# Last two slots in an order of their own, tile 0 searched in raw scores, and a reciprocal moved from VectorE to GpSimd

## The chip, the cores and the metric

The kernel runs on one core of a Trainium2 chip. The metric is the device time of one launch in microseconds. Engines are called as the profile calls them: PE (TensorE matmul), PEld (its weight loads), DVE (VectorE), ACT (ScalarE), POOL (GpSimd) and SP (SyncE, which only issues DMAs here).

## The reference

A block of two layers over x (4 x 1024 rows of 256), each behind a layernorm and added back to x through a gate. The first is cross-attention with 16 heads on 77 keys, of which each row and head keeps the 64 largest scores. The second is a recurrent cell: four time steps (the first axis of x), a state of 256 for each of 1024 rows, and an output that needs the state after the last step.

```python
x = x + tanh(g_xattn) * xattn(layernorm(x), ctx, ctx, mask, 64, ...)
#   scores = q k^T / sqrt(16); keep the 64 largest of 77; softmax; @ v; @ wo
x = x + tanh(g_ffn) * ffn(layernorm(x), ...)
#   step: ft = sigmoid(xt wf + c uf); it = sigmoid(xt wi + c ui); gt = tanh(xt wc + c uc); c = ft*c + it*gt
#   h = tanh(x wo + c_final uo + bo)       for all four steps
```

## The kernel before

The 4096 rows are 32 tiles of 128 rows (T = 32); two tiles make one of 16 recurrence blocks (IT = 16), and block k needs the state that block k - 4 left. The work is a hand-made software pipeline: every engine runs its own list `slot(i, u)` for t = 2i + u = 0 to 31, in which each engine does different stages of different tiles. Semaphores tie the lists together, and each engine executes its list strictly in order. In slot t:

- DVE (L664) searches tile t. It takes the 8 largest of the negated scores per head (`largest`, L655), replaces them (`take_out`, L661), takes the largest again and replaces 5 more; 13 of 77 are dropped. In the middle stand the layernorm statistics of tile t - 2 (L685, which wait for POOL's residual of that tile) and the row minimum of tile t + 1 (L696), near the end the reciprocal of the softmax sums of tile t - 1 (L711).
- POOL (L451) does `residual(t - 2)` (L442), with u = 0 the state update (L503, L461, L511), with u = 1 bias adds and first-layernorm terms; then the second layernorm's inverse deviation of tile t - 2 (L360 to L365, with a power by -0.5), `from_least(t + 1)` (L447, the minimum added to the scores, without which DVE can't begin slot t + 1), `divide(t - 1)` (L378, context times reciprocal), and with u = 0 `old_part_of` and `state_low` (L519 to L530), with u = 1 `input_gate` (L496).
- PE (L1308) does scores of t + 1, transposes and context of tile t - 1, the gate products of block i - 2, the transpose of `divide`'s result (L1379), then the projection (L1400).
- ACT copies, exponentiates and applies the gates. Its `ctxs` (L944) is what `divide` reads, its `attn` (L973) what `residual` reads.

Tile 0 is special: its minimum and its addition are done by DVE in three pieces (L612, L619) before slot 0. After slot 31 comes slot(16, 0) and then a tail written by hand: layernorm, gates and state of the last block, the output products with the final state (`out_state`), additions, tanh, and stores.

Of the kernel before, what the change touches and what calls it, by code (L numbers as in the profile page):

```python
# [37 lines left out]
P = 128  # L38
# [71 lines left out]
def there(t, n=T):  # L110

    return not isinstance(t, int) or 0 <= t < n
# [7 lines left out]
WARM = 9  # L120
# [11 lines left out]
def build(nc, x, ctxT, mask, w_attn, w_ffn, cols, brows, gates, out):  # L132
    x_rows = x.rearrange("b n d -> (b n) d")
    out_rows = out.rearrange("b n d -> (b n) d")
    with ExitStack() as stack:
# [32 lines left out]
        minus_half = sb("minus_half", [P, 1])  # L168
# [62 lines left out]
        warm_set, raw0_in, min0_in, kbd0_set = sem("warm_set"), sem("raw0_in"), sem("min0_in"), sem("kbd0_set")  # L231
        x_in, held = [sem(f"x_in{n}") for n in range(4)], sem("held")
# [31 lines left out]
        last_h_copied = sem("last_h_copied")  # L264
# [5 lines left out]
        def gate_bank(k, g):  # L270
            if own_banks(k):
                return s_ps[:, g]
            if isinstance(k, int) and k == IT - 1:
                return (g_ps[:], pt_ps[1][:], s_ps[:, 0])[g]
            return g_ps[:]

        def state_bank(j):
            return (g_ps[:], o_ps[:], s_ps[:, 2], s_ps[:, 1])[j]
# [40 lines left out]
        def _(pool):  # L319
# [4 lines left out]
            nc.gpsimd.memset(minus_half[:], -0.5).then_inc(pool_set, 1)  # L324
            nc.gpsimd.memset(first_row[:], 0.0).then_inc(row_set, 1)
            pool.wait_ge(row_set, 1)
            for a in range(3):
                nc.gpsimd.memset(first_row[ROW_TILE * a:ROW_TILE * a + 1], 1.0).then_inc(row_set, 1)
            pool.wait_ge(row_set, 4)
# [120 lines left out]

            def slot(i, u):  # L451
# [25 lines left out]
                if t == 1:  # L477
                    weights_low(range(4))
# [8 lines left out]
                if u == 0 and there(i - 2, IT) and not slot_is(i, IT):  # L487
                    old_part_of(i - 2)
# [78 lines left out]
            pipeline(pool, slot, FIRST, IT, BEGIN, END)  # L567
            bias_rows()
            slot(IT, 0)
            inverse_deviation(T - 1, mv2, ve2, rs2, nm2, ln2_var, ln2_eps, rs2_in, rstd2, yhat_in)  # L570

        @block.vector
        def _(dve):
# [41 lines left out]
            def from_least(n):  # L615

                a, h0, h1 = FIRST_PIECES[n]
                dve.wait_ge(min0_in, n + 1)
                return nc.vector.tensor_tensor(neg[:, 0, h0:h1], neg[:, 0, h0:h1],  # L619
                                               negmin[:, 0, h0:h1].rearrange("p (h o) -> p h o", o=1)  # L620
                                               .broadcast_to([P, h1 - h0, NK]), ALU.add)

# [17 lines left out]
            set_up_values(0)  # L640
# [3 lines left out]
            set_up_values(2)  # L644
# [19 lines left out]
            def slot(i, u):  # L664
                t = 2 * i + u
                if u == 0 and slot_is(i, IT):
                    state_low(0)
                if there(t):

                    hold(dve, held, neg_in, t + 1)  # L670
                    largest(top1, u, range(FIRST_HEADS))
                if there(t):
                    largest(top1, u, range(FIRST_HEADS, H)).then_inc(top1_in, 1)
# [19 lines left out]
                if there(t + 1):  # L693
                    s, v = t + 1, 1 - u
                    at_least(dve, raw_in, s)
                    nc.vector.tensor_reduce(negmin[:, v], neg[:, v], AX.X, ALU.min, negate=True  # L696
# [8 lines left out]
                if u == 0 and slot_is(i, IT):  # L705
                    for b in range(B):
                        add_state(0, b)
# [25 lines left out]
            def add_state(j, b):  # L733
# [4 lines left out]
                if k == IT - 1:  # L738
                    dve.wait_ge(last_h_copied, 1)
                else:  # L740
                    dve.wait_ge(gate_done, 4 * (k + 1))
# [23 lines left out]
            def twice_state(n):  # L765
# [3 lines left out]
                else:  # L769
# [12 lines left out]
            slot(IT, 0)  # L782


            finish(0, 0)
            finish(0, 1)
            dve.wait_ge(attn_ps, T)
# [10 lines left out]
            finish(0, 2)  # L798
            finish(0, 3)
            state_low(1)  # L800
            twice_old_part(0)
            dve.wait_ge(last_yTh_in, 1)
            nc.vector.tensor_tensor(last_yTl[:].rearrange("p k u n -> p (k u n)"), pt_ps[0][:],
                                    last_yTh[:].rearrange("p k u n -> p (k u n)").bitcast(F32), ALU.subtract
                                    ).then_inc(last_yTl_in, 1)
            twice_state(0)
            state_low(2)
            for b in range(B):
                add_state(1, b)
            for b in range(B):  # L810
                finish(1, b)
            for b in range(B - 1):
                add_state(2, b)
            twice_old_part(1)
            finish(2, 0)
            finish(2, 1)
            twice_state(1)
            state_low(3)
# [7 lines left out]
            add_state(3, 3)  # L826
# [4 lines left out]
        def _(act):  # L831
# [122 lines left out]
            def tanhs(j, bs):  # L954

                for b in bs:
                    k = IB * b + j
                    if k == IT - 2:
                        act.wait_ge(out_in_ps, 1)
                        h = state_bank(j)  # L960
                    else:
# [4 lines left out]
            def slot(i, u):  # L966
# [7 lines left out]
                if there(t - 1):  # L974
                    s, v = t - 1, 1 - u

                    at_least(act, kept_in, s + 1)
# [58 lines left out]
                if u == 0 and there(k, IT) and not slot_is(i, IT):  # L1036
                    at_least(act, state_in, IB + k)
                    gate(k, 0)
                if u == 0 and slot_is(i, IT):
                    tanhs(0, (0, 1))  # L1040
# [14 lines left out]
                if u == 0 and slot_is(i, IT):  # L1055
                    at_least(act, state_in, IB + k)
                    gate(k, 0)
# [11 lines left out]
                if u == 1 and slot_is(i, IT - 1):  # L1069
                    last_high(0)  # L1070
# [16 lines left out]
            def last_gate(g):  # L1087

                act.wait_ge(last_gate_ps, g + 1)
                for m in range(KD):  # L1090
# [4 lines left out]
                    else:  # L1095
# [4 lines left out]
            keys(0)  # L1100
            normalise(0)
            normalise(1)
            keys(1)
            turned(0)
            turned(1)
            act.wait_ge(row_come, 32)
# [6 lines left out]
            pipeline(act, slot, FIRST, IT, BEGIN, END)  # L1113
            slot(IT, 0)


            tanhs(0, (2, 3))
            last_high(1)
            act.wait_ge(yT_ps, IT - 1)
            act.wait_ge(rstd2, T)  # L1120
            nc.scalar.activation(yhat[:, 1:2], xres[:, T - 1:T, :], ACT.Identity, bias=nm2[:], scale=rs2[:]
                                 ).then_inc(yhat_in, 1)
            gate(IT - 2, 1)
            act.wait_ge(yT_ps, IT)
            nc.scalar.activation(last_yTh[:].rearrange("p k u n -> p (k u n)"), pt_ps[0][:], ACT.Copy
                                 ).then_inc(last_yTh_in, 1)
            gate(IT - 2, 2)
            last_high(2)
            tanhs(1, range(B))
            act.wait_ge(last_state_in, 1)  # L1130
            last_gate(0)
            tanhs(2, (0,))
            last_gate(1)
            tanhs(2, (1,))
            last_gate(2)
            tanhs(2, (2,))
            last_high(3)
            tanhs(2, (3,))
            act.wait_ge(out_in_ps, 2)
            nc.scalar.activation(hpre[:, IT - 1].rearrange("p u d -> p (u d)"), pt_ps[0][:], ACT.Copy  # L1140
                                 ).then_inc(last_h_copied, 1)
# [3 lines left out]
        def _(pe):  # L1145
# [8 lines left out]
            def keys():  # L1154

                pe.wait_ge(ctx_come, 32)
                for m in range(KD):
# [110 lines left out]
            def out_state(j):  # L1268
# [6 lines left out]
                elif j == 1:  # L1275
                    pe.wait_ge(last_x2_in, 1)
                    pe.wait_ge(ctxT_in, T)
                else:
                    pe.wait_ge(gate_done, 4 * (IT - 2) + 5 - j)
                mm(state_bank(j)[:], first_row[0:3 * ROW_TILE],  # L1280
                   bo_rows[0:3 * ROW_TILE].rearrange("p (o d) -> p o d", o=1).broadcast_to([3 * ROW_TILE, 2, D]),
                   start=True, stop=True)
                for uu in range(2):
                    last = products(state_bank(j)[:, uu * D:(uu + 1) * D],
# [3 lines left out]
                last.then_inc(u_ps, 1)  # L1288
# [19 lines left out]
            def slot(i, u):  # L1308
# [7 lines left out]
                if u == 0 and slot_is(i, IT):  # L1316
                    out_state(0)
# [27 lines left out]
                if there(t - 1):  # L1345
                    s, v = t - 1, 1 - u
                    b = i // IB if u == 1 else (i - 1) // IB

                    at_least(pe, ctxs_in, s)
                    if u == 1:  # L1350
                        at_least(pe, q_in, i + 2, IT)
                    else:
                        at_least(pe, gate_done, 4 * k)
                    for c in range(KC):
                        h0, nh = chunk_heads(c)
                        if c % 4 == 0:
                            at_least(pe, probT_in, 3 * s + c // 4 + 1)
# [136 lines left out]
```

## Time and profile before

| what | value |
|---|---|
| median of 3 runs | 492.38 us (488.94 to 492.59) |
| the profiled execution | 490.56 us, of which the span is 488.8 us |
| granted PE clock over the span | 0.952 |
| busy | DVE 94%, PE 93%, ACT 68%, POOL 66% |

The span runs from the first to the last instruction; 1.76 us of the execution's time lie around it. A timeline row gives start, duration, engine, line, operation, output and inputs, and in brackets the idle time before it and what ended it. Matmul rows overlap, and a busy PE need not be at its peak.

### The profile page before, as it was taken

What the parts mean: (1) busy time and instruction counts of PE and PEld (TensorE: products, weight loads), DVE (VectorE), ACT (ScalarE), POOL (GpSimd) and SP (SyncE); (2) the same over time, 40 slices, a digit from 0 to 9 for tenths busy, and PEclk for the clock granted to TensorE, in tenths of its full rate; (3) what the DMA queues carried; (4) which work ended last, traced back from release to release, by engine and by line L of the source; (5) the groups of instructions that cost most, each with busy time, mean ns of one, the idle gap of its engine ahead of it and who ended that gap; (6) DMA issues with size and microseconds to landing.
All of it is one profiled execution on the core that took longest, in us unless ns stands there. A gap on an engine that the chain in (4) does not pass through costs nothing.

```text
span 488.8 us, 12157 instructions
## 1 busy us (share of the span) xinstructions
PE 453.0 (93%) x3273; PEld 392.7 (80%) x3273; DVE 459.3 (94%) x3350; ACT 332.6 (68%) x752; POOL 324.6 (66%) x440
## 2 busy tenths in 40 slices
PE   7888859999999999999999999999999999889891
PEld 4555648888888898989889888888888989789891
DVE  4799999999999999999999999999999999985695
ACT  3585657777768778676877777777667575645553
POOL 5978555867676858585867767687868584828200
PEclk9955978999999999999999999999999999979997
DMA  8920000000000000000000000000000000000234
GB/s 276 299 91 1 2 1 1 2 2 2 1 2 2 2 2 1 2 2 2 1 3 2 2 1 2 2 3 1 1 2 2 1 1 2 1 1 2 89 115 142
DMA packets 12883, 13.06 MB, mean 27 GB/s; under 512 B 1168, under 2 KB 12688, under 8 KB 12816
## 3 DMA queue, kind: packets, MB, share of 16 engines
q1 hardware_dynamic: 12384, 12.25, 7.9%
q8 instruction: 26, 0.43, 0.4%
q14 instruction: 41, 0.34, 0.2%
q10 hardware_dynamic: 432, 0.05, 0.1%
HBM read 8.10 MB, written 4.19 MB: 25 GB/s over the span
## 4 chain that ended last, share of the span: by engine, by line
DVE 80%; PE 11%; issue 3%; POOL 2%; ACT 1%; DMA 1%; SPq 0%; POOLq 0%; ACTq 0%; DVEq 0%
DVE top L655 26%; DVE neg L661 21%; DVE kept L661 20%; DVE negmin L696 8%; PE g_ps L1248 2%; PE s_ps L1248 2%; DVE st L685 2%; PE c_ps L1358 1%; DVE rden L711 1%; DMA hpre<-w_attn_dram 1%; PE s_ps L1303 1%; PE pt_ps L1210 1%; PE pt_ps L1248 1%; PE o_ps L1400 1%; DVE xres L749 1%
## 5 line engine op out<-in xcount | busy, mean ns | idle before, releaser
L655 DVE MAX8 top<-neg 128x8 f32<-128x77 f32 x1024 | 151.0, 241 | 0.1
L661 DVE MATCH_REPLACE8 neg<-top,neg 128x77 f32<-128x77 f32 x512 | 108.2, 230 | 0.0
L661 DVE MATCH_REPLACE8 kept<-top,neg 128x77 f32<-128x77 f32 x512 | 107.6, 242 | 0.0
L447 POOL TENSOR_TENSOR neg<-neg,negmin 128x1232 f32<-128x1232 f32 x31 | 69.7, 2249 | 37.0 <-DVE negmin L696 36.9
L1358 PE MATMUL c_ps<-vbd,probT 128*128 128x51 f32 (+2 forms) x640 | 77.1, 278 | 0.0
L1358 PEld LDWEIGHTS c_ps<-vbd,probT 128*128 128x128 f32 (+1 forms) x640 | 76.0, 196 | 0.4
L913 ACT ACTIVATE probT<-pt_ps,escale 128x512 f32<-128x512 f32 x64 | 44.3, 696 | 35.4 <-PE pt_ps L1210 35.4
L1210 PE MATMUL pt_ps<-ident,kept 128*128 128x128 f32 x320 | 49.0, 285 | 9.1 <-ACT kept L978 7.2
L1303 PE MATMUL s_ps<-kbd,qT 64*128 64x154 f32 (+2 forms) x320 | 56.7, 407 | 0.0
L442 POOL TENSOR_TENSOR xres<-xres,attn 128x256 f32<-128x256 f32 x31 | 22.8, 735 | 45.0 <-ACT attn L973 44.2
L1303 PEld LDWEIGHTS s_ps<-kbd,qT 64*128 64x128 f32 (+1 forms) x320 | 34.5, 197 | 20.4 <-issue 15.5
L661 DVE MATCH_VALUE_LOAD kept<-top,neg 128x8 f32 x512 | 49.2, 96 | 0.0
L1210 PEld LDWEIGHTS pt_ps<-ident,kept 128*128 128x128 f32 x320 | 35.3, 142 | 16.7 <-ACT kept L978 11.2
L661 DVE MATCH_VALUE_LOAD neg<-top,neg 128x8 f32 x512 | 44.1, 86 | 1.0
L696 DVE TENSOR_REDUCE negmin<-neg 128x16 f32<-128x1232 f32 x31 | 44.5, 1436 | 0.0
L978 ACT ACTIVATE kept<-kept 128x1232 f32<-128x1232 f32 x32 | 39.1, 1223 | 0.8 <-DVE kept L661 0.8
L1248 PE MATMUL g_ps<-state_h,wfh 128*128 128x256 f32 x172 | 39.4, 311 | 0.0
L1400 PE MATMUL o_ps<-wa,ctxnT 128*128 128x256 f32 x128 | 36.7, 411 | 1.7 <-ACT ctxnT L1051 1.5
L1051 ACT ACTIVATE ctxnT<-o_ps 128x256 f32<-128x256 f32 x32 | 12.3, 383 | 37.2 <-PE o_ps L1379 37.2
L1248 PE MATMUL g_ps<-state_h,wfl 128*128 128x256 f32 x172 | 35.0, 285 | 0.0
L1248 PE MATMUL g_ps<-yTl,wfh 128*128 128x256 f32 x168 | 34.9, 289 | 0.0
L1248 PE MATMUL g_ps<-state_l,wfh 128*128 128x256 f32 x172 | 34.8, 284 | 0.0
(233 smaller groups left out, 1171.4 us busy)
## 6 DMA issues: line engine op xcount, KB each, us to landing
xres<-x_dram SPq DMA_DIRECT2D x16, 256.0 KB, 5.0
out_dram<-xres SPq DMA_DIRECT2D x16, 256.0 KB, 2.2
hpre<-w_ffn_dram SPq DMA_DIRECT2D x1, 2048.0 KB, 12.3
hpre<-w_attn_dram SPq DMA_DIRECT2D x2, 256.0 KB, 4.9
brow<-brows_dram SPq DMA_DIRECT2D x1, 384.0 KB, 6.0
hpre<-ctxT_dram SPq DMA_DIRECT2D x1, 308.0 KB, 3.5
wa<-w_attn_dram SPq DMA_DIRECT2D x1, 256.0 KB, 5.4
wa<-w_attn_dram SPq DMA_DIRECT2D x8, 32.0 KB, 5.4
```

The source lines that it names most:

```text
L442: nc.gpsimd.tensor_tensor(xres[:, s], xres[:, s], attn[:], ALU.add).then_inc(x2_in, 1)
L447: nc.gpsimd.tensor_tensor(neg[:, v], neg[:, v], negmin[:, v].rearrange("p (h o) -> p h o", o=1) .broadcast_to([P, H, NK]), ALU.add).then_i ...
L655: done = nc.vector.max(top[:, h], neg[:, u, h])
L661: done = nc.vector.match_replace(dst[:, u, h], top[:, h], neg[:, u, h], -BIG)
L696: nc.vector.tensor_reduce(negmin[:, v], neg[:, v], AX.X, ALU.min, negate=True).then_inc(min_in, 1)
L913: nc.scalar.activation(probT[:, v, 4 * g:4 * g + 4].rearrange("p c n -> p (c n)"), bank[:], ACT.Exp, scale=escale[:, bass.ds(b, 1)]).then_ ...
L978: nc.scalar.activation(kept[:, v], kept[:, v], ACT.Abs).then_inc(mag_in, 1)
L1210: last = nc.tensor.transpose(pt_ps[(u + g) % 2][0:rows(c), (c % 4) * P:(c % 4 + 1) * P], kept[:, 1 - u].rearrange("p h n -> p (h n)") [:, ...
L1248: last = mm(dst, a, b, start=start and n == 0, stop=stop and n == len(terms) - 1, **checks)
L1303: last = mm(s_ps[:, a, o * NK:(o + n) * NK], qT[r0:r1, m, v], kbd[r0:r1, (i + 1) // IB, c:c + n, :].rearrange("p h n -> p (h n)"), start=F ...
L1358: last = mm(c_ps[:, h0 * (DH + 1):(h0 + nh) * (DH + 1)], probT[0:rows(c), v, c], vbd[0:rows(c), bass.ds(b, 1), c, 0:nh * (DH + 1)] .rearra ...
L1400: last = mm(o_ps[:, D:2 * D], ctxnT[:, v, m], wa[:, 1, m, :], start=(m == 0), stop=(m == KD - 1))
```

## The change

Three things. First, the reciprocal leaves DVE: POOL takes it as a power by -1 (128 x 16) right before the multiplication in `divide`. Second, tile 0 is searched in its raw scores; its minimum is added by POOL to the result instead (`first_from_least`), ahead of ACT's absolute value. DVE's three additions go, its value set-up moves behind the first maxima, and the start-up order of PE and ACT changes (keys in two halves, three quarters of the value products behind the first scores, 13 warm-up matmuls for 9, two of the eight weight subtractions one slot later). Third, slots 31 and 32 of POOL, ACT and PE and the tail of DVE are written out by hand, with gate products split into an old part (state) and a new part (input), other banks, and the last block's output summed on PE (a second `out_state(3, pt_ps[0])`) instead of by DVE.

```diff
             def divide(s, v):
                 at_least(pool, ctxT_ps, s - 1)
+                at_least(pool, ctxn_in, s)
+                pool.wait_ge(ctxs_in, s + 1)
+                nc.gpsimd.tensor_tensor(rden[:], ctxs[:].rearrange("p (h d) -> p h d", d=DH + 1)[:, :, DH],
+                                        minus_one[:].broadcast_to([P, H]), ALU.pow).then_inc(rden_in, 1)
                 pool.wait_ge(rden_in, s + 1)
                 nc.gpsimd.tensor_tensor(ctxn[:, v].rearrange("p (h d) -> p h d", d=DH),
...
+            def first_from_least():
+                pool.wait_ge(kept_in, 1)
+                pool.wait_ge(min0_in, 3)
+                nc.gpsimd.tensor_tensor(kept[:, 0], kept[:, 0],
+                                        negmin[:, 0].rearrange("p (h o) -> p h o", o=1)
+                                        .broadcast_to([P, H, NK]), ALU.add).then_inc(kept0_in, 1)
...
                 if t == 1:
+                    first_from_least()
                     weights_low(range(4))
...
-                if t == 1:
-                    weights_low(range(4, 8))
+                if t in (1, 2):
+                    weights_low(range(2 * t + 2, 2 * t + 4))
...
-                if there(t - 1):
-                    at_least(dve, ctxs_in, t)
-                    at_least(dve, ctxn_in, t - 1)
-                    nc.vector.reciprocal(rden[:], ctxs[:].rearrange("p (h d) -> p h d", d=DH + 1)[:, :, DH]
-                                         ).then_inc(rden_in, 1)
...
-            least(0)
-            least(1)
-            from_least(0)
-            least(2)
-            from_least(1)
-            from_least(2).then_inc(neg_in, 1)
...
+                if t == 0:
+                    for n, (a, h0, h1) in enumerate(FIRST_PIECES):
+                        least(n)
+                        done = largest(top1, 0, range(h0, h1))
+                    done.then_inc(top1_in, 1)
+                    set_up_values(0)
+                    set_up_values(2)
...
+            slot(IT - 1, 0)
+            residual(T - 3)
+            deviation(T - 3)
             bias_rows()
...
+            divide(T - 2, 0)
+            input_gate(IT - 3)
+            input_part_of(IT - 3)
+            new_state(IT - 3)
+            state_low(IT - 1)
+            residual(T - 2)
+            deviation(T - 2)
+            divide(T - 1, 1)
+            deviation(T - 1)
...
-            add_state(3, 3)
...
-            out_state(3)
+            out_state(3).then_inc(u_ps, 1)
+            out_state(3, pt_ps[0]).then_inc(last_u_ps, 1)
```

## Rows read from the trace of the kernel before

**Rows 1.** The page: busy time by engine, and the chain that ended last.
```profile
PE 453.0 (93%) x3273; PEld 392.7 (80%) x3273; DVE 459.3 (94%) x3350; ACT 332.6 (68%) x752; POOL 324.6 (66%) x440
DVE 80%; PE 11%; issue 3%; POOL 2%; ACT 1%; DMA 1%; SPq 0%; POOLq 0%; ACTq 0%; DVEq 0%
```

**Rows 2.** Windows, two slots: length, busy us of PE, PEld, DVE, ACT, POOL, clock.
```profile
250.29:276.58 26.29, 26.03 (x202) 23.20 (x202) 26.22 (x206) 20.00 (x47) 19.52 (x26) 1.00 0.00 1
```

**Rows 3.** Timeline of DVE: the statistics in slot 2 and in slot 30.
```profile
49.98 0.42 DVE L685 BATCH_NORM_STATS2 st<-xres 128x6 f32<-128x256 f32 x1
...
418.27 0.42 DVE L685 BATCH_NORM_STATS2 st<-xres 128x6 f32<-128x256 f32 x1
```

**Rows 4.** Timeline of POOL over two slots, from residual to residual.
```profile
258.18 0.75 POOL L442 TENSOR_TENSOR xres<-xres,attn 128x256 f32<-128x256 f32 x1 [2.69 <-ACT attn L973]
...
264.07 0.23 POOL L419 TENSOR_SCALAR nm<-mv 128x2 f32<-128x2 f32 x1
...
267.43 0.62 POOL L378 TENSOR_TENSOR ctxn<-ctxs,rden 128x256 f32<-128x256 f32 x1 [0.23 <-DVE rden L711]
...
271.35 0.73 POOL L442 TENSOR_TENSOR xres<-xres,attn 128x256 f32<-128x256 f32 x1
...
278.09 2.25 POOL L447 TENSOR_TENSOR neg<-neg,negmin 128x1232 f32<-128x1232 f32 x1 [1.93 <-DVE negmin L696]
280.57 0.62 POOL L378 TENSOR_TENSOR ctxn<-ctxs,rden 128x256 f32<-128x256 f32 x1 [0.23 <-DVE rden L711]
...
284.48 0.74 POOL L442 TENSOR_TENSOR xres<-xres,attn 128x256 f32<-128x256 f32 x1 [2.71 <-ACT attn L973]
```

**Rows 5.** Timeline of PE: the transposes of the divided context, one per slot.
```profile
255.32 0.39 PE L1379 MATMUL o_ps<-ident,ctxn 128*128 128x128 f32 x2
...
268.59 0.38 PE L1379 MATMUL o_ps<-ident,ctxn 128*128 128x128 f32 x2
```

**Rows 6.** POOL's powers (L363, L428, L408) and a multiplication (L431); group rows, one timeline row.
```profile
L363 POOL TENSOR_TENSOR rs<-ve,minus_half 128x1 f32<-128x1 f32 x32 | 18.1, 565 | 2.7
L428 POOL TENSOR_TENSOR rs<-ve,minus_half 128x2 f32<-128x2 f32 x11 | 7.9, 722 | 0.9
...
L431 POOL TENSOR_TENSOR nm<-nm,rs 128x2 f32<-128x2 f32 x11 | 2.1, 195 | 0.9
...
18.52 1.04 POOL L408 TENSOR_TENSOR rs<-ve,minus_half 128x4 f32<-128x4 f32 x1
```

**Rows 7.** Timeline of DVE in one slot: statistics, then the next tile's minimum.
```profile
260.55 0.42 DVE L685 BATCH_NORM_STATS2 st<-xres 128x6 f32<-128x256 f32 x1
...
263.43 1.43 DVE L696 TENSOR_REDUCE negmin<-neg 128x16 f32<-128x1232 f32 x1
```

**Rows 8.** Timeline of ACT: the context copied for the division.
```profile
265.61 0.40 ACT L944 ACTIVATE ctxs<-c_ps 128x272 f32<-128x272 f32 x1 [1.03 <-PE c_ps L1358]
```

**Rows 9.** The chain in order of time, where PE waited for POOL's division.
```profile
425.16 0.63 POOL ctxn L378
425.79 0.14 issue
425.92 0.42 PE o_ps L1379 x2
```

**Rows 10.** The start: PE's warm-up and value products (timeline), DVE's additions (group).
```profile
1.25 4.02 PE L1152 MATMUL c_ps<-warm 128*128 128x512 bf16 x9 [1.25 <-DVE warm L623]
...
13.30 1.89 PE L1168 MATMUL g_ps<-hpre 128*77 128x256 f32 x8
...
L619 DVE TENSOR_TENSOR neg<-neg,negmin 128x462 f32<-128x462 f32 (+1 forms) x3 | 1.7, 580 | 0.0
```

**Rows 11.** The end, timeline of DVE: a reciprocal of slot 31.
```profile
439.12 0.25 DVE L711 RECIPROCAL rden<-ctxs 128x16 f32<-128x16 f32 x1 [2.34 <-ACT ctxs L944]
```

**Rows 12.** Windows, columns as in rows 2, two with PE pauses and one after.
```profile
54.00:57.00 3.00, 2.45 (x16) 2.19 (x16) 3.00 (x24) 1.89 (x5) 2.46 (x2) 1.00 0.00 0
...
424.00:425.00 1.00, 0.28 (x3) 0.07 (x1) 1.00 (x10) 0.92 (x3) 0.92 (x1) 1.00 0.00 0
...
429.00:430.00 1.00, 0.26 (x1) 0.27 (x2) 1.00 (x9) 0.68 (x1) 0.63 (x1) 0.50 0.00 0
```

More of the change, by code:

```diff
@@ L665, in slot @@
                 t = 2 * i + u
[L666 to L673, printed above, removed]
+                if t == 0:
[5 more added lines that the diff above has]
+                    set_up_values(2)
+                elif there(t):
+                    at_least(dve, neg_in, t)
+                    largest(top1, u, range(H)).then_inc(top1_in, 1)
                 if AHEAD <= t + AHEAD < ON_ACT:
@@ new lines, in _ @@
+            context(T - 2)
+            gate(IT - 3, 2)
+            turned_context(T - 2, 0)
+            state_high(IT - 1)
+            magnitudes(T - 1, 1)
+            attention(T - 2)
+            gate(IT - 3, 3)
+            exps(IT, 0, (0, 1))
+            last_high(1)
+            exps(IT, 0, (2,))
+            act.wait_ge(state_in, IB + IT - 2)
+            gate(IT - 2, 0)
+            second_norm(T - 2, 0)
+            context(T - 1)
+            tanhs(0, (0, 1))
+            turned_context(T - 1, 1)
@@ L1287, in out_state, with bias_row, old_products @@
                                     skip_group_check=True)
-                last.then_inc(u_ps, 1)
+                return last
+            def bias_row(dst):
+                mm(dst, first_row[0:3 * ROW_TILE],
+                   bo_rows[0:3 * ROW_TILE].rearrange("p (o d) -> p o d", o=1).broadcast_to([3 * ROW_TILE, 2, D]),
+                   start=True, stop=True)
+            def old_products(k, g, chunks=range(KD)):
+                for m in chunks:
+                    done = products(gate_bank(k, g)[:, m * 2 * P:(m + 1) * 2 * P], of_state(k, g, m),
+                                    start=(m == 0), stop=False, skip_group_check=True)
+                return done
@@ L1345, in slot @@
                 if there(t - 1):
[L1346 to L1357, printed above, removed]
-                        last = mm(c_ps[:, h0 * (DH + 1):(h0 + nh) * (DH + 1)], probT[0:rows(c), v, c],
-                                  vbd[0:rows(c), bass.ds(b, 1), c, 0:nh * (DH + 1)]
-                                  .rearrange("p b n -> p (b n)"),
-                                  start=(c == 0), stop=(c == KC - 1), skip_group_check=True)
-                    last.then_inc(ctx_ps, 1)
+                    context(i, u)
                 if there(k, IT):
@@ L1394, in slot @@
                 if there(t - 1):
-                    s, v = t - 1, 1 - u
-                    at_least(pe, ctxT_in, s + 1)
-                    if s == 0:
-                        pe.wait_ge(wo_come, 16 * H // 2)
-                    for m in range(KD):
-                        last = mm(o_ps[:, D:2 * D], ctxnT[:, v, m], wa[:, 1, m, :], start=(m == 0),
-                                  stop=(m == KD - 1))
-                    last.then_inc(attn_ps, 1)
+                    project(t - 1, 1 - u)
+                if u == 0 and slot_is(i, IT - 1):
+                    gate(k, 1, (1,))
                 if u == 1 and there(k, IT):
@@ L1441, in _ @@
-            for g in range(3):
-                for m in range(KD):
-                    done = products(gate_bank(last_k, g)[:, m * 2 * P:(m + 1) * 2 * P],
-                                    of_state(last_k, g, m), start=(m == 0), stop=False,
-                                    skip_group_check=True)
-            done.then_inc(last_parts, 1)
-            out_state(2)
+            pipeline(pe, slot, FIRST + 1, IT - 1, BEGIN, END)
+            slot(IT - 1, 0)
+            before, last_k = IT - 2, IT - 1
@@ new lines, in _ @@
+            pe.wait_ge(mag_in, T - 1)
+            transposes(T - 2, 1, (0,))
+            pe.wait_ge(raw_in, T - 1)
+            pe.wait_ge(state_l_in, IT - 1)
+            old_products(before, 0)
+            transposes(T - 2, 1, (1, 2))
+            old_products(before, 1)
+            pe.wait_ge(probT_in, 3 * (T - 2) + 2)
+            turn_yhat(before)
+            context(IT - 1, 1)
+            pe.wait_ge(gate_done, 4 * (IT - 3) + 2)
+            gate(IT - 3, 2, (0, 1))
+            turn_context(T - 2, 0)
@@ new lines, in _ @@
+            old_products(before, 2)
+            project(T - 2, 0)
+            pe.wait_ge(ctxs_in, T - 1)
+            out_input(c_ps, yTh, yTl).then_inc(gate_ps, 1)
+            pe.wait_ge(mag_in, T)
+            pe.wait_ge(yT_in, IT - 1)
+            transposes(T - 1, 0, (0, 1))
+            out_state(0).then_inc(u_ps, 1)
+            transposes(T - 1, 0, (2,))
+            pe.wait_ge(yTl_in, IT - 1)
+            new_products(before, 0, last_yTh, last_yTl).then_inc(gate_ps, 1)
+            context(IT, 0)
@@ L1448, in _ @@
+            pe.wait_ge(ctxT_in, T)
+            old_products(last_k, 1)
+            pe.wait_ge(gate_done, 4 * before + 1)
+            old_products(last_k, 2).then_inc(last_parts, 1)
             pe.wait_ge(last_yTh_in, 1)
             pe.wait_ge(last_yTl_in, 1)
[L1450 to L1454 removed]
+            new_products(last_k, 0, yTh, yTl).then_inc(last_gate_ps, 1)
```

273 lines of the change are left out of this document (164 added, 109 removed).

## The prediction

> **What bounds the kernel now.** I read the page first: DVE is busy for 94% of the span and PE for 93%, and the chain that ended last runs through DVE for 80% of its length [rows 1]. The reader is to see two nearly full engines, of which DVE sets the pace. The windows over two slots of the middle say how full: in 26.29 us DVE works 26.22 and PE 26.03, ACT 20.00 and POOL 19.52 [rows 2]. So POOL has 6.8 us of room in two slots, by its sum. DVE's timeline gives the pitch: from the statistics in slot 2 to those in slot 30 are 368.29 us, 13.15 us for each of 28 slots [rows 3].
>
> A sum of busy time is not room, though: what matters is where POOL's work stands in order. In POOL's timeline it waits 2.69 us for ACT's attn before the residual of an even slot, and 1.93 us for DVE's minimum in an odd one; the division follows `from_least` in each slot [rows 4]. PE reaches the transposes of the divided context 13.27 and 13.02 us apart (268.59 - 255.32, and 255.32 + 26.29 - 268.59), with its other work packed between them [rows 5]. So PE, too, has little room for a later division.
>
> **The power on POOL, the edit that decides.** Removed: one reciprocal of 0.25 us per slot on DVE [rows 11]; it may overlap its neighbours, so it is worth 0 to 0.25 us a slot. Added: one power of 128x16 on POOL per slot, ahead of the division. The trace has powers of one, two and four elements per partition: 565, 722 and 1040 ns [rows 6]. That is a line, 157 ns for the second element and 159 for each of the next two; extended to 16 it gives 0.565 + 15 x 0.16 = 2.96 us. Below it is bounded by the four-element row, 1.04 us, if the rest were to run for nothing; above, by a tenth over the line, 3.3 us. I take 2.96: three rows lie on the line, and the exponent is the only thing that differs.
>
> The Trainium skill (GPSIMD Engine Reference, section 3.1, elementwise accounting) has GpSimd about half as fast as VectorE on an elementwise operation. By it the moved reciprocal would be an estimated 0.5 us, and the change would be free; a plain multiplication of POOL takes 195 ns on two elements where the power takes 722 [rows 6], so the trace does not put a power under that rule. What would follow from it is the rival "cheap power" below.
>
> Who waits: the power waits for `ctxs`, which ACT ends at 266.01 [rows 8], before `from_least` ends, so that wait costs nothing. Queued behind it on POOL are the division, `old_part_of` and `state_low` or `input_gate`, and the residual; for the division waits PE (transposes, projection, then the next scores), for the residual DVE's statistics. I follow POOL around two slots, each step as it would stand with nothing idle that need not be.
>
> Even slot, from the start of the residual: work without a pause to the end of L419 (264.07 + 0.23 - 258.18), 6.12 us [rows 4]. DVE's minimum would be there earlier: residual 0.75, a step of 0.1 (estimated from the 0.14 us between POOL's end and PE's start [rows 9]), then 263.43 + 1.43 - 260.55 = 4.31 from the statistics to the end of the minimum [rows 7], 5.2 in all. Then `from_least` 2.25 and 0.05, the power 2.96 and 0.1, and from the division to the next residual 271.35 - 267.43 = 3.92 [rows 4]. Sum 15.4 us.
>
> Odd slot: here the minimum is later than POOL's own work, 0.73 + 0.1 + 4.31 + 0.05 = 5.2 us. Then 2.3 and 3.06, the division 0.62, and the path through PE and ACT back to the residual: 284.48 - 281.19 = 3.29 before [rows 4], of which a PE that is already waiting saves some (it starts 0.14 us after the division [rows 9], in place of 0.42), 3.1. Sum 14.3 us.
>
> Together 29.7 us where 26.29 were: POOL's loop takes the pace from DVE, 14.84 us a slot in place of 13.15, and DVE then stands at its statistics. Over 28 slots that is 28 x 1.69 = +47.3 us. By the bounds of the power: at 1.04 the loop is 25.9 and DVE keeps the pace; at 3.3 it is 30.4, +57 us. The power may cost up to (26.29 - 23.8) / 2 = about 1.25 us before POOL becomes the bound. The reciprocals that DVE loses give nothing while DVE waits.
>
> **Tile 0 and the start.** DVE loses 1.7 us of additions ahead of its first maxima, and PE's value products, 1.89 us for a half, stand behind the first scores [rows 10]; together 0 to 3.6 us. Four more warm-up matmuls of 0.45 us (4.02 / 9) end near 7 us and may take back half a microsecond. `first_from_least` puts a full-tile addition of about 2.25 us (that of `from_least` [rows 4]) between tile 0's search and its context, and the power puts 2.96 on top, so the residual that DVE's statistics of slot 2 need comes no earlier. I take 0 for the start with a slow power and -2.5 with a cheap one. The moved weight subtractions are the same work on POOL, hidden in slots that have no gates yet; without that cover they would join the loop once.
>
> **The tail.** In slot 31 DVE waited 2.34 us for the sums of tile 30 before its reciprocal [rows 11]; that wait goes from DVE. Splitting the gate products lets PE do the old halves early. Against it the last two divisions each stand 2.96 - 0.25 = 2.7 us later on the path that ends the kernel, 5.4 us, because PE's transposes and everything of the last layernorm wait for them; their cover would be the old gate products, and those are only a part. Bounds: -5 (twice the wait) to +5.4. I take 0 with a slow power and -4 with a cheap one.
>
> **The sum.** The profiled execution is 490.56 us, span 488.8. 490.56 + 47.3 = 537.9; this execution lies 1.8 us under the median of 492.38, so against the median 539.7: 540 us. Its own range: the power 2.7 to 3.3 (-15 to +10), start and tail (-7 to +5): 520 to 556.
>
> **The rivals.**
>
> *Cheap power*, ending on the other side: the 16 elements cost under about 1.25 us, because the loop overlaps elements or a power by -1 has a shorter way. For it: only one row has more than two elements, and none has this exponent. Against it: the three rows show no gain from two to four. DVE would keep the pace, and the gains count: 32 reciprocals of 0 to 0.25, half of it 4 us; start 2.5, tail 4. 492.4 - 10.5 = 482 us, 474 to 489. It decides from 1.25 us down.
>
> *Half-cheap power*, 1.3 to 2.6 us: at 1.8 the loop is 27.4, +0.53 a slot, +15, less some 6 at the ends: about 501, between 488 and 520.
>
> *A slow PE clock on top.* With 14.84 us a slot and 13.15 of PE work, PE stands about 1.7 us at the transposes in each slot. After a pause of that sort at 424 us (busy 0.28 of 1 us) and further ones behind it, the granted clock was 0.50, that is 1.2 GHz, at 429; but at 54 to 57 us PE was busy for 2.45 of 3 us and kept 1.00, that is 2.4 GHz [rows 12]. The new pauses are one tenth of a slot, nearer to the second row. If it falls, and some 4 us of work in every other slot take twice as long, that is 2 us a slot on average, of which the pause itself covers 1.2 to 1.5: 0.5 to 0.8 us more a slot, +14 to +22, 554 to 566 us.
>
> **Chances.** Forecast 0.57, slow clock on top 0.16, half-cheap 0.10, cheap 0.17. The time is the forecast's, 540. The range leaves out the cheap power and the lower part of the half-cheap one, 0.2 together: 505 to 575. About 1% (5 us) is what a measurement of this kernel can tell from no change. Faster by over 1%: the cheap case and a sliver of the next, 0.18; within 1%: 0.03; slower: 0.79.
>
> **What would show it.** The group of the power on POOL: near 2960 ns, or under 1250. The pitch of DVE's statistics: 14.8 us, or 13.0. New waits of DVE at L685 for POOL's residual, 1.5 to 2.5 us a slot, and of PE at the transposes for POOL's division; POOL waiting no more for the minimum in even slots; POOL's busy share from 66% to some 78%. In the tail, one wait less for DVE, and a longer way from ctxs to the division. The prediction is wrong if the power is cheap, if DVE keeps its pace in spite of a 3 us power (then POOL's order has slack that I have not seen), or if the granted clock leaves 1.0 in the middle.

## The result, and the profile after

The changed kernel takes 545.76 us (543.28 to 547.87, 4 runs) where the kernel before it took 492.49 on the same chip (488.94 to 493.46, 4 runs): 1.109 times as long [1.102, 1.117]. The profiled execution is one of 547.11 us with a span of 545.4, 56.6 more than before.

The page after, busy time by engine, the granted clock in 40 slices, and the chain that ended last, to be held against [rows 1]:

```profile
PE 467.0 (86%) x3290; PEld 398.1 (73%) x3290; DVE 456.0 (84%) x3314; ACT 333.1 (61%) x751; POOL 418.8 (77%) x474
...
PEclk9956869999989898999999999999999999979898
...
POOL 43%; PE 28%; ACT 11%; issue 11%; DVE 5%; DMA 1%; SPq 0%; POOLq 0%; ACTq 0%; DVEq 0%
```

DVE, which made up 80% of the chain, is down to 5%; POOL has 43%, and its busy share rose from 66% to 77%. The groups of the power and of `from_least` (busy us and mean ns, then idle time ahead of them):

```profile
L381 POOL TENSOR_TENSOR rden<-ctxs,minus_one 128x16 f32<-128x16 f32 x32 | 93.4, 2918 | 14.5 <-ACT ctxs L968 14.5
L453 POOL TENSOR_TENSOR neg<-neg,negmin 128x1232 f32<-128x1232 f32 x31 | 69.8, 2250 | 10.3 <-DVE negmin L719 10.3
```

The power takes 2918 ns: more than the addition over 1232 elements, and twelve times the 0.25 us that DVE's reciprocal of the same 16 took [rows 11]. The Trainium skill (GPSIMD Engine Reference, section 3.1) has an elementwise addition take 1.96 times as long on GpSimd as on VectorE. The trace does not agree with that for this operation: its factor is twelve.

DVE's statistics, slots 2 and 30, to be held against [rows 3], and the waits that are new (total, times, longest):

```profile
50.66 0.43 DVE L706 BATCH_NORM_STATS2 st<-xres 128x6 f32<-128x256 f32 x1 [3.40 <-POOL xres L448]
...
470.26 0.43 DVE L706 BATCH_NORM_STATS2 st<-xres 128x6 f32<-128x256 f32 x1 [1.36 <-POOL xres L448]
```

```profile
PE o_ps L1406 <- POOL ctxn L384: 58.3, 32, 6.3
DVE st L706 <- POOL xres L448: 58.3, 30, 4.4
```

28 slots take 419.60 us, 14.99 each. DVE stands about 2 us in each slot for POOL's residual, PE about as long for the division.

Two slots of POOL's timeline, to be held against [rows 4]:

```profile
262.69 0.73 POOL L448 TENSOR_TENSOR xres<-xres,attn 128x256 f32<-128x256 f32 x1 [2.73 <-ACT attn L1000]
...
268.67 2.25 POOL L453 TENSOR_TENSOR neg<-neg,negmin 128x1232 f32<-128x1232 f32 x1
270.88 2.92 POOL L381 TENSOR_TENSOR rden<-ctxs,minus_one 128x16 f32<-128x16 f32 x1
273.88 0.62 POOL L384 TENSOR_TENSOR ctxn<-ctxs,rden 128x256 f32<-128x256 f32 x1
...
277.62 0.73 POOL L448 TENSOR_TENSOR xres<-xres,attn 128x256 f32<-128x256 f32 x1
...
282.79 2.25 POOL L453 TENSOR_TENSOR neg<-neg,negmin 128x1232 f32<-128x1232 f32 x1 [0.35 <-DVE negmin L719]
285.46 2.91 POOL L381 TENSOR_TENSOR rden<-ctxs,minus_one 128x16 f32<-128x16 f32 x1 [0.41 <-ACT ctxs L968]
...
292.10 0.74 POOL L448 TENSOR_TENSOR xres<-xres,attn 128x256 f32<-128x256 f32 x1 [2.44 <-ACT attn L1000]
```

The even slot is 277.62 - 262.69 = 14.93 us, the odd one 14.48. In the even slot nothing but POOL's own list stands between the residual and the next residual; in the odd slot POOL waits 0.41 us for `ctxs`, which comes back in the experiments.

### The profile page after: what moved, and what is told of

It is laid out like the page before. It is cut to its first block, busy times and chain, and to the rows that moved or that the text cites. A ratio compares the mean times of both kernels' runs of the same rounds, so it can differ in the third digit from the quotient of the medians.

```text
span 545.4 us, 12154 instructions
## 1 busy us (share of the span) xinstructions
PE 467.0 (86%) x3290; PEld 398.1 (73%) x3290; DVE 456.0 (84%) x3314; ACT 333.1 (61%) x751; POOL 418.8 (77%) x474
## 4 chain that ended last, share of the span: by engine, by line
POOL 43%; PE 28%; ACT 11%; issue 11%; DVE 5%; DMA 1%; SPq 0%; POOLq 0%; ACTq 0%; DVEq 0%
POOL rden L381 17%; PE g_ps L1319 8%; PE o_ps L1416 6%; POOL neg L453 5%; POOL ctxn L384 4%; PE pt_ps L1281 4%; POOL state L526 3%; POOL gate_in L518 3%; PE o_ps L1406 2%; ACT kept L1008 2%; POOL xres L448 2%; PE c_ps L1395 2%; PE pt_ps L1327 2%; PE s_ps L1433 2%; POOL rs L365 2%
## 5 line engine op out<-in xcount | busy, mean ns | idle before, releaser
L381 POOL TENSOR_TENSOR rden<-ctxs,minus_one 128x16 f32<-128x16 f32 x32 | 93.4, 2918 | 14.5 <-ACT ctxs L968 14.5
L1406 PE MATMUL o_ps<-ident,ctxn 128*128 128x128 f32 x64 | 14.1, 305 | 58.3 <-POOL ctxn L384 58.3
L706 DVE BATCH_NORM_STATS2 st<-xres 128x6 f32<-128x256 f32 x30 | 12.8, 428 | 58.3 <-POOL xres L448 58.3
L937 ACT ACTIVATE probT<-pt_ps,escale 128x512 f32<-128x512 f32 x64 | 44.3, 697 | 28.3 <-PE pt_ps L1281 28.2
L1433 PE MATMUL s_ps<-kbd,qT 64*128 64x154 f32 (+2 forms) x320 | 59.9, 423 | 0.0
L1406 PEld LDWEIGHTS o_ps<-ident,ctxn 128*128 128x128 f32 x64 | 6.8, 148 | 66.9 <-issue 62.5
L1433 PEld LDWEIGHTS s_ps<-kbd,qT 64*128 64x128 f32 (+1 forms) x320 | 36.5, 206 | 22.5 <-issue 17.4
L680 DVE MATCH_VALUE_LOAD kept<-top,neg 128x8 f32 x512 | 47.1, 92 | 0.0
L680 DVE MATCH_VALUE_LOAD neg<-top,neg 128x8 f32 x512 | 42.9, 84 | 1.0
L1416 PE MATMUL o_ps<-wa,ctxnT 128*128 128x256 f32 x128 | 40.4, 445 | 0.2 <-ACT ctxnT L1079 0.2
```

The source lines that it names most:

```text
L381: nc.gpsimd.tensor_tensor(rden[:], ctxs[:].rearrange("p (h d) -> p h d", d=DH + 1)[:, :, DH], minus_one[:].broadcast_to([P, H]), ALU.pow). ...
L680: done = nc.vector.match_replace(dst[:, u, h], top[:, h], neg[:, u, h], -BIG)
L937: nc.scalar.activation(probT[:, v, 4 * g:4 * g + 4].rearrange("p c n -> p (c n)"), bank[:], ACT.Exp, scale=escale[:, bass.ds(b, 1)]).then_ ...
L1416: last = mm(o_ps[:, D:2 * D], ctxnT[:, v, m], wa[:, 1, m, :], start=(m == 0), stop=(m == KD - 1))
L1433: last = mm(s_ps[:, a, o * NK:(o + n) * NK], qT[r0:r1, m, v], kbd[r0:r1, (i + 1) // IB, c:c + n, :].rearrange("p h n -> p (h n)"), start=F ...
```

## The experiments

**The reciprocal back on DVE, the other two parts kept.**

```diff
-                nc.gpsimd.tensor_tensor(rden[:], ..., minus_one[:].broadcast_to([P, H]), ALU.pow).then_inc(rden_in, 1)
+                if there(t - 1):
+                    reciprocal(t - 1)      # DVE, where it stood; the last one behind twice_old_part(0)
```

> The changed kernel with the reciprocal back on DVE, as before, all else of the change kept. Theory (POOL's loop with the power sets the pace): DVE's statistics come every 13.15 us again, no wait of DVE for POOL's residual, and what is left are the gains of start and tail: 480 to 488 us. Rival (the other two parts of the change, or PE's lower clock, slow the kernel): over 500 us, with a pitch over 13.5 us.

It takes 482.16 us (482.08 to 482.32) against 490.13: 0.982 times as long [0.978, 0.987], so it beats both kernels. The same two statistics, with no wait left in front of them:

```profile
48.68 0.41 DVE L709 BATCH_NORM_STATS2 st<-xres 128x6 f32<-128x256 f32 x1
...
416.95 0.42 DVE L709 BATCH_NORM_STATS2 st<-xres 128x6 f32<-128x256 f32 x1
```

The pitch is 13.15 us again, as in [rows 3]. The power costs all that was lost, and hides a gain of about 8 us in the other parts: the start is 1.3 us shorter, and from the statistics of slot 30 to the end it is 480.5 - 416.95 = 63.5 us instead of 488.8 - 418.27 = 70.5.

**The power alone, on the kernel before.** (The reverse edit on the other kernel: DVE's reciprocal out, the four lines of the power into `divide`.)

> The kernel before with nothing but the power moved to POOL. Theory: the 28 slots cost 51 us as in the changed kernel and the two last powers up to 5 us in the tail: 540 to 550 us, pitch 15.0 us. Rival (much of the loss belongs to the hand-written slots and the new start): 510 to 525 us.

Missed: it takes 556.16 us, 1.135 times as long [1.128, 1.141], 6 us over the upper end of the expectation. The pitch, 14.93 us, is that of the changed kernel: 49.7 us in 28 slots. Of the rest, 2.3 us lie ahead of slot 2 and 11.3 at the end, 552.0 - 470.21 = 81.8 us from slot 30 on, where before had 70.5. Over that end, up to where PE has no more work, the granted clock was 0.88, against 0.93 in the changed kernel. Whether the order of before suffers more from late divisions or from the clock is not told apart.

**A power over fewer heads: length or handover?**

```diff
-                nc.gpsimd.tensor_tensor(rden[:], ...[:, :, DH], minus_one[:].broadcast_to([P, H]), ALU.pow)
+                nc.gpsimd.tensor_tensor(rden[:, 0:4], ...[:, 0:4, DH], minus_one[:].broadcast_to([P, 4]), ALU.pow)
```

> The changed kernel with the power taken of the first 4 of 16 heads; the other heads are divided by a constant, so this part of the result is left out. The power should last 1.04 us, as the row of four elements did before. Theory: the loop over two slots falls by 2 x 1.88 us to 25.7, under DVE's 26.3, so DVE keeps the pace again: pitch 13.0 to 13.2 us, 478 to 490 us. Rival (not the length of the power but the wait and the handover on POOL cost the time): over 515 us.

> The changed kernel with the power over 8 of the 16 heads; the other 8 are divided by a constant, so that part of the softmax is left out. Theory (the power costs by the element, a line through the 1025 ns of 4 and the 2918 ns of 16; and POOL's loop takes the pace only where it is longer than DVE's 13.05 us a slot): the power is 1.66 us, the loop 14.1 + 13.0 = 27.1 us, pitch 13.5, and with 484.15 us for 4 heads the time is 492 to 500 us. Rival (there is slack in the order, and 8 heads are still hidden): 483 to 488 us. Other rival (the cost is in steps or rises faster than the line): a power of 1.9 us or more, 501 us and more.

Their groups, 4 heads and then 8:

```profile
L382 POOL TENSOR_TENSOR rden<-ctxs,minus_one 128x4 f32<-128x4 f32 x32 | 32.8, 1025 | 11.9 <-ACT ctxs L969 11.9
```

```profile
L382 POOL TENSOR_TENSOR rden<-ctxs,minus_one 128x8 f32<-128x8 f32 x32 | 52.9, 1653 | 11.1 <-ACT ctxs L969 10.9
```

With 4 heads it takes 484.15 us (one run), with most slots at 13.05; with 8 heads 498.46 us (497.43 to 499.11), 1.014 times as long as before [1.008, 1.020], pitch (428.07 - 49.21) / 28 = 13.53. In the 28 slots the handover to POOL costs nothing; the length does, and by the element: 157 ns from 4 to 8 and 158 from 8 to 16. (At the end something more is lost: with 4 heads 482.3 - 415.91 = 66.4 us from slot 30 on, 2.9 more than with the reciprocal on DVE, of which two powers of 1.03 us in place of 0.25 make 1.6.) The 8-head loop is 2 x 13.53 = 27.06 us, and a pair at DVE's own pace 26.1, so by this estimate the power begins to cost at 1.65 - (27.06 - 26.1) / 2 = about 1.17 us.

**The power twice in a row.**

```diff
+                for again in range(2):
                     ... the same power ...
-                pool.wait_ge(rden_in, s + 1)
+                    pool.wait_ge(rden_in, 2 * s + again + 1)
```

> The changed kernel with the power taken twice, one after the other, with the same result. Theory: the whole second power (2.92 us and 0.1) stands in the loop in every slot: pitch 15.0 + 3.0 = 18.0 us, time 545 + 28 x 3.0 + 6 in the tail = 630 to 640 us. Rival (POOL's power only reveals a PE that is short of time, so part of a second power hides in it): under 610 us.

Missed: 694.87 us (one run), and a pitch of (606.36 - 53.38) / 28 = 19.75 us, 4.76 more for a power of 2.91. PE now stands some 5 us per slot at the transposes. Windows of two adjacent stretches (columns as in [rows 2]):

```profile
300.00:304.00 4.00, 0.39 (x2) 0.00 (x0) 3.84 (x31) 0.08 (x1) 3.84 (x3) 1.00 0.00 0
304.00:308.00 4.00, 3.27 (x11) 2.31 (x12) 0.00 (x0) 1.11 (x3) 3.66 (x4) 0.51 0.00 0
```

After the pause PE works on at 0.51, that is 1.2 GHz, and all that waits for it is late a second time. The same is to be seen in the changed kernel, in part of it:

```profile
148.00:152.00 4.00, 2.45 (x15) 1.50 (x14) 3.97 (x33) 1.64 (x6) 3.84 (x4) 1.00 0.00 2
152.00:156.00 4.00, 4.00 (x14) 2.35 (x14) 1.79 (x15) 2.37 (x5) 3.64 (x5) 0.57 0.01 2
164.00:168.00 4.00, 2.52 (x21) 1.96 (x21) 3.97 (x33) 1.35 (x7) 3.13 (x3) 1.00 0.01 2
168.00:172.00 4.00, 4.00 (x29) 3.19 (x27) 1.73 (x15) 3.23 (x7) 2.24 (x3) 1.00 0.00 0
```

From 140 to 263 us the clock falls after every second pause, and eight slots there take 15.3 to 15.8 us. Whether the clock makes them long or only goes with them is what the next two kernels tell.

**PE kept busy through its pause.**

```diff
                 at_least(pe, attn_in, s)
+                for n in range(FILL):      # 12; with the power twice, 36
+                    mm(o_ps[:, D:2 * D], warm[:, 0:P], warm[:, 0:D], start=True, stop=True)
                 at_least(pe, ctxn_in, s + 1)
```

> The changed kernel, with 12 small bf16 products (128x128 by 128x256, about 0.11 us each at the full clock) put into PE's list ahead of its wait for the divided context, so that PE works through its pause of 1.5 to 1.7 us there. Their result is overwritten. Theory (between 140 and 263 us of the changed kernel the pauses let the granted clock fall to 0.50 once every second slot, and the eight slots of 15.3 to 15.8 us come from that): the long slots go, the pitch of DVE's statistics is 14.6 to 14.8 us throughout, the granted clock over the span is above 0.97, and the time is 538 to 542 us. Rival (the long slots have another cause, the clock only follows them): the time stays at 544 to 549 us and the long slots stay. Third case: the small products stand in the way of the transposes, 550 us and more.

> The kernel with the power taken twice, with 36 of the same small products ahead of PE's wait for the divided context, where it pauses some 5 us. Theory (a second power costs its own length of 2.92 us and a step of about 0.1, and what e4_power_twice lost beyond that, some 2 us a slot, came from the granted clock at 0.50 after each pause): the pitch falls from 20.0 us to 17.7 to 18.2, the granted clock over the span rises from 0.85 to above 0.95, and the time is 625 to 645 us. Rival (the second power costs more than its length on POOL itself, or delays another engine): pitch 19.5 to 20.5, 685 to 700 us.

The first takes 535.58 us (535.27 to 538.7), 10.2 less than the changed kernel and under the 538 that I had expected at the least, for work that is thrown away; the second 630.72 us (630.62 to 630.82), 64 less than without it. The same windows as above, PE filled:

```profile
148.00:152.00 4.00, 3.86 (x27) 2.50 (x24) 3.41 (x27) 1.24 (x4) 3.84 (x5) 1.00 0.00 0
152.00:156.00 4.00, 3.48 (x30) 3.12 (x30) 2.75 (x25) 3.46 (x6) 3.69 (x7) 1.00 0.01 2
```

And the clock in 40 slices: one power and PE filled; the power twice; the power twice and PE filled:

```profile
PEclk9958879999999999999999999999999999999998
```

```profile
PEclk9857688888889988889988888998889988989989
```

```profile
PEclk9858979999999999999999999999999999999998
```

DVE's statistics of slots 2 and 30, one power and PE filled:

```profile
49.72 0.43 DVE L707 BATCH_NORM_STATS2 st<-xres 128x6 f32<-128x256 f32 x1 [2.21 <-POOL xres L449]
...
462.26 0.43 DVE L707 BATCH_NORM_STATS2 st<-xres 128x6 f32<-128x256 f32 x1 [1.23 <-POOL xres L449]
```

The long slots are gone. One power gives mostly slots of 14.36 and 15.08 us in turn, (462.26 - 49.72) / 28 = 14.73; two give 17.70. The second power then costs 2.97 us a slot, its length and a step, and the clock 19.75 - 17.70 = 2.05 us a slot in the kernel with two. The clock was the cause of the long slots. Two more pairs of kernels, further down, say the same: the 28 slots take 424.1 and 423.3 us unfilled, 412.1 and 412.5 filled.

**POOL's order: a step moved out of the even slot.**

```diff
-                if u == 0 and there(i - 1, IT):
+                if u == 0 and slot_is(i, IT - 1):
                     state_low(i - 1)
                 if u == 1 and there(i - 2, IT):
                     input_gate(i - 2)
+                if u == 1 and there(i - 1, IT):
+                    state_low(i - 1)
```

> The changed kernel with POOL's state_low (one subtraction of about 1.3 us) moved from the end of the even slot, where the residual stands right behind it, to the end of the odd slot, where POOL waits 2.4 us for ACT's attn anyway. Theory (POOL's list is a chain: in an odd slot it runs over the minimum and over PE and ACT's attn, in an even one over POOL's own work, so a step moved from the full place to the empty one shortens the pair of slots): the even slot loses 0.6 to 0.9 us and the odd one nothing, the pitch falls from 14.99 to 14.4 to 14.7, and the time is 530 to 538 us. Rival (the pair is held by a sum, PE's work with its pauses or POOL's, and the wait only moves): pitch 14.9 to 15.1, 543 to 549 us.

> The two edits together: the small products in PE's pause (e5_pe_filled) and state_low at the end of the odd slot (e7_state_low_later), so that the granted clock no longer blurs what the order is worth. Theory (the order is worth 0.4 us a slot and in e7_state_low_later the clock took it back): even slots of 14.4 and odd of 14.3 us, pitch 14.3 to 14.5, 522 to 530 us against the 535.6 of e5_pe_filled. Rival (the pair is held elsewhere, by ACT and PE on the way from the division to attn, and the freed step only becomes a longer wait for attn): pitch 14.6 to 14.8, 533 to 538 us.

No gain: 547.41 us (544.79 to 548.3) without the filling, and with it 534.96 (534.0 to 535.21) against 535.58. The slots become 14.60 and 14.85 us; their sum stays 29.45. My theory of the order falls. POOL's odd slot in the filled kernel, state_low moved:

```profile
270.27 0.74 POOL L449 TENSOR_TENSOR xres<-xres,attn 128x256 f32<-128x256 f32 x1 [0.93 <-ACT attn L1003]
...
278.29 2.91 POOL L382 TENSOR_TENSOR rden<-ctxs,minus_one 128x16 f32<-128x16 f32 x1 [0.58 <-ACT ctxs L971]
```

The residual is earlier, but the power then waits 0.58 us for `ctxs`. The chain in order of time shows by which way; here the changed kernel, one odd slot, from division to division (start, us, what):

```profile
273.88 0.63 POOL ctxn L384
...
274.65 0.43 PE o_ps L1406 x2
...
275.16 0.39 ACT ctxnT L1079
...
275.59 1.15 PE o_ps L1416 x4
...
276.82 0.07 ACT attn L1000
...
277.19 1.23 ACT kept L1008
...
279.13 2.85 PE g_ps L1319 x24
...
284.89 0.41 ACT ctxs L968
...
285.46 2.92 POOL rden L381
...
288.45 0.63 POOL ctxn L384
```

It doesn't go through POOL's list: it runs from the division through PE and ACT's `attn` and `kept` to the context of the next tile, and back to the power, 288.45 - 273.88 = 14.57 us. In the segment behind it, the chain is on POOL's list only from the residual at 292.10 to the division, and state_low stands behind that division. It isn't on the chain in either segment, so to move it frees nothing.

**The last two reciprocals back on DVE.**

```diff
+                if s < T - 2:
                     ... wait for ctxs, power ...
+            # DVE: reciprocal(T - 2) in slot 31, reciprocal(T - 1) behind twice_old_part(0)
```

> The changed kernel with the reciprocals of the last two tiles back on DVE, as the kernel before had them; those of tiles 0 to 29 remain powers on POOL. Theory (each of the two last powers stands on the path that ends the kernel for its length less that of a reciprocal, 2.92 - 0.25 = 2.67 us): 5.3 us less in the stretch from the statistics of slot 30 to the end, 75.1 to about 69.8 us, and 538.5 to 542 us in all. Rival one (the old gate products cover the late division, and the 4.6 us that the tail grew by have another cause): 544 to 548 us. Rival two (what PE loses in the tail grows by waits behind the power, or by the clock): 8 us less or more, 533 to 538 us.

> The small products in PE's pause (e5_pe_filled) and the reciprocals of the last two tiles on DVE (e8_tail_division), so that the clock doesn't blur what the last two powers cost. From the statistics of slot 30 to the end e1_division_back takes 63.5 us, e5_pe_filled 71.3 and the changed kernel 75.1. Theory (two slots at the slower pace, 2 x 1.6 = 3.2 us, and the two powers on the path to the end, 4 to 5.3 us, make the difference of e5_pe_filled; the rest of the changed kernel's tail is clock): the stretch is 66 to 67.5 us and the time 530.5 to 532.5 us, 3.5 to 5 us under e5_pe_filled. Rival (the last powers are covered, the tail grows by the pace alone): 534.5 to 537 us.

Without the filling it takes 541.34 us (537.07 to 543.31), 4.4 less than the changed kernel and as expected; but its profiled execution has 540.4 - 473.34 = 67.1 us from slot 30 on, where the changed kernel has 75.1 and the filled one 533.6 - 462.26 = 71.3. That is 8.0 less than the changed kernel, more than the 5.3 of the two powers. With the filling 534.73 us (532.88 to 536.07), and 69.4 us in that stretch: by the medians hardly a gain. That run doesn't tell the theories apart, because the small products stand in the way there. PE at the last division, both edits together:

```profile
501.22 1.48 PE L1417 MATMUL o_ps<-warm 128*128 128x256 bf16 x12
502.54 0.38 PE L1420 MATMUL o_ps<-ident,ctxn 128*128 128x128 f32 x2
```

POOL's division had ended at 501.29, so the transposes came 1.2 us late. I should have left the products out of the last two tiles. The last powers do cost time, then. How much, the clock in this stretch tells. Windows from the statistics of slot 30 to where PE has no more work: the changed kernel; state_low moved; the last two reciprocals on DVE (all three without the filling):

```profile
470.26:540.00 69.74, 59.16 (x443) 56.00 (x441) 47.73 (x221) 36.26 (x74) 34.33 (x39) 0.93 0.13 43
...
474.08:540.00 65.92, 55.18 (x443) 52.40 (x441) 47.53 (x220) 36.13 (x74) 34.38 (x39) 1.00 0.14 45
...
473.34:536.00 62.66, 54.96 (x443) 52.37 (x441) 50.44 (x224) 36.79 (x76) 29.30 (x37) 1.00 0.16 52
```

The kernel with state_low moved has both last powers on POOL, and at a clock of 1.00 its stretch takes 545.6 - 474.08 = 71.5 us, as long as with the filling. Against 67.1 the two powers cost about 4.4 us at the full clock. The other 3.6 of the 8.0 are the changed kernel's clock.

**Tile 0's additions back on DVE, on the first experiment's kernel.**

```diff
-                    first_from_least()                              # POOL, slot 1
-                        least(n)
-                        done = largest(top1, 0, range(h0, h1))      # DVE, per piece
+                    least(0); least(1); from_first(0); least(2); from_first(1); from_first(2)
+                    largest(top1, 0, range(H))                      # all after the additions
```

> e1_division_back with tile 0's three additions back on DVE ahead of its first maxima, and POOL's first_from_least gone. Theory (the additions, 0.47 and 1.18 us in the rows of the kernel before, stand on the path of the start): 1.0 to 1.8 us more, 483.2 to 484.0 us. Rival (DVE waits in slot 1 or 2 for something else, POOL's part of the set-up or the residual, and the additions are covered): 481.5 to 482.6 us.

It takes 483.36 us (482.84 to 483.74), 1.2 more than with the search in raw scores, and the statistics of slot 2 begin 1.16 us later:

```profile
49.84 0.41 DVE L720 BATCH_NORM_STATS2 st<-xres 128x6 f32<-128x256 f32 x1
```

So tile 0 is worth about 1.2 us, nearly all of the start's gain; the two kernels ran on two chips, and one trace of each was read, so the size is not firmer than that. The other 7 us are in the last two slots and the tail.

## Why the prediction was right, and where not

Where the time went, by the statistics of slots 2 and 30 (us):

| kernel | to slot 2 | 28 slots | slot 30 to the end | span |
|---|---|---|---|---|
| before | 49.98 | 368.29 | 70.5 | 488.8 |
| changed | 50.66 | 419.60 | 75.1 | 545.4 |
| changed, PE filled | 49.72 | 412.54 | 71.3 | 533.6 |
| changed, reciprocal on DVE | 48.68 | 368.27 | 63.5 | 480.5 |

**The power's price** held: 2.96 us from the line through three rows, 2.92 measured, and the 4- and 8-head kernels lie on the line too. Its range did not: a power of 2.7 us would have taken off 28 x 0.26 = 7 us, not the 15 that I put down.

**POOL takes the pace** held: forecast 29.7 us for two slots, 29.41 measured in the pair shown, where the clock stays up. The even slot was 0.5 shorter than forecast (14.93 for 15.4) and the odd one 0.2 longer (14.48 for 14.3), so part of the agreement is luck. The new waits of DVE and PE stand where they were named, and the break-even of 1.25 us was about 1.17.

**"The power waits for `ctxs`, so that wait costs nothing"** failed in odd slots. At the pace of before `ctxs` came ahead of `from_least`'s end; at the new one PE starts a tile's work only after the late division, and `ctxs` is late with it. My odd slot went over DVE's minimum (14.3 us); the chain went over PE and ACT (14.57). The two ways are nearly as long, so the sum was near though one of its loops was the wrong one. POOL's steps behind the even slot's division, which my even slot counted, are not on the chain either. The experiment with state_low, built on those loops, therefore failed.

**28 x 1.69 = +47.3 us** was +51.3. At the full clock it is 412.54 - 368.29 = +44.3; the remaining 7 are the clock.

**The slow clock on top**, a rival at 0.16 with 14 to 22 us, happened in part. With it came a sign of being wrong that I had set myself, a granted clock that leaves 1.0 in the middle: it was 0.57 from 152 to 156 us. On that point the forecast failed. Between the changed kernel and the filled one lie 11.8 us of span (10.2 by the medians): 7.1 in the slots, 3.8 in the end, 0.9 ahead of slot 2. The 0.9 is not shown to be the clock's: slot 2's statistics begin at 49.7 to 50.1 us in the three filled kernels with one power per slot and at 50.0 to 50.7 in the three like them without filling. The condition for the drop, a PE standing 1.5 to 1.7 us per slot, was there in every slot; the drop followed only in some, and not in the same ones in each kernel (with state_low moved, 12.0 us were lost in the slots and almost nothing in the end). Why in those isn't settled: PE was busy 2.45 of 4 us ahead of a drop and 2.52 of 4 where none came.

**The tail at 0** was a small difference of two terms that were both too small. The written-out slots and tail save 7.0 us (I had 4 with a cheap power, 5 as a bound). Part of the 7.0 may be the clock's: from slot 30 to where PE has no more work it was 0.94 before and 1.00 with the reciprocal on DVE, and no run tells the parts apart.

```profile
418.27:480.00 61.73, 54.94 (x418) 52.20 (x416) 46.07 (x220) 33.86 (x70) 24.20 (x35) 0.94 0.13 44
...
416.95:476.00 59.05, 53.17 (x431) 51.24 (x429) 50.28 (x226) 35.22 (x73) 24.64 (x35) 1.00 0.16 55
```

The power takes 71.3 - 63.5 = 7.8 back at the full clock, not 5.4. About 4.4 are the last two powers. I had forgotten that slots 30 and 31, too, run at the slower pace, some 2 x 1.6 us outside the 28, which is nearly all of the rest. The net is +0.8 with PE filled, near the 0; in the changed kernel, with its clock, it was +4.6.

**The cheap power's rival**, 482 us, is the time of the kernel with the reciprocal on DVE, 482.16, but by other terms: 1.3 and 7.0 us at the two ends, where 2.5, 4 and 4 for the reciprocals were put down. A reciprocal that leaves DVE is worth at most the 0.1 us a slot between 13.15 and the 13.05 of most slots with 4 heads.

So 540 against 545.8 is a right mechanism for the power, a sum at the full clock 2.5 us too high (47.3 where 44.8 was measured with PE filled), and some 11 us of a clock effect that I had named and priced but left out of the forecast. That the two errors have opposite signs is luck. The traced execution, 547.1 us, lies 9.2 over its own sum of 537.9; the medians hide a part of that, because this execution is 1.4 over its median and I had added 1.8 for the one before.

## What to carry to other kernels

Before an operation is moved to an engine with room, look for rows of that very operation on that engine with more than one size: here three powers of 1, 2 and 4 elements gave the price of 16, and a sum of busy time (POOL at 66%) would have said that there is room for it. Then follow the loop around the engines at the new pace, not at the old one, because waits that cost nothing now can end last once another engine sets the pace. And where a change lets PE stand, look at the granted clock behind each pause: to fill the pause with products that nobody reads gave back 10 us here, and 64 with a pause of 5 us. They have to fit into the pause: where the wait was shorter, they made the transposes 1.2 us late.

## What I had not expected

- Behind a pause of some 1.5 us in a slot of 15, PE's granted clock fell in some slots (0.57 from 152 to 156 us, where 0.50 is the lower level, 1.2 GHz) and not in others; with the pause filled by 12 products of 128x256, it did not.
- That the line has no gain anywhere up to 16 elements, after a chance of 0.17 for a cheap power: POOL's power takes 1025, 1653 and 2918 ns for 4, 8 and 16 elements of a partition, 157 to 158 ns for each one more.
